# Criss-cross attention on one core: six projection items of the head stand beside every second column score pair

## Chip, cores and metric

The kernel runs on one core of a Trainium2 chip. The metric is the device time of one execution in microseconds, the median of several. One more execution was taken with the hardware profiler; all rows below come from it.

## What is computed

The reference, cut to what matters (x is 8 x 512 x 96 x 96, float32; q and k have 64 channels):

```python
q = einsum('bchw,oc->bohw', x, Wq) + bq      # k with Wk, bk; v with Wv, bv (512 channels)
eH = einsum('bchw,bcpw->bhwp', q, k)         # along the column, diagonal set to -inf
eW = einsum('bchw,bchp->bhwp', q, k)         # along the row
att = softmax(concatenate([eH, eW], axis=3), axis=3)
outH = einsum('bcpw,bhwp->bchw', v, att[..., :H])
outW = einsum('bchp,bhwp->bchw', v, att[..., H:])
return gamma * (outH + outW) + x
```

## The kernel before

The eight images ("batches") are worked in a pipeline of two: while the attention of batch b runs, the projections of batch b + 1 are made. Float32 products are made of three float16 ones (high x high, high x low, low x high).

**Items.** A batch's projections are cut into 36 blocks of 256 pixels, and each block into three items, 108 in all. Items with `sub` 0 and 1 are v for 128 pixels: twelve 512-column matmuls on TensorE (L1033 to L1035), the high half on ScalarE (`high_v`, L591), the low half on VectorE (`low_v`, L812), a store on ScalarE's queue. The item with `sub` 2 is q and k for 256 pixels: twelve 256-column matmuls, `evac_qk` on VectorE (L821), a copy on ScalarE (L607), a subtraction on GpSimd (L468), a store. Beside them ScalarE and VectorE split each loaded block of x into halves (`split_hi`, `split_lo`, L804), and ScalarE's queue loads the blocks of x, some two blocks ahead.

**A batch of attention.** Each engine has the same order written out by hand in its own `batch`:

1. head: `HEAD` = 20 items, while SyncE waits for the stores of the batch before and loads q and k (48 transfers, `load_qk`, L356 to L361), then the first two chunks of `x_next` (L343, two transfers each), then the first four loads of v (L368);
2. 24 score pairs, each of 8 strips: 12 of rows (`p < NP`), each with an item, and 12 of columns without one. A pair is 16 matmuls of 96 columns on TensorE (L1073, L1074), for columns also two of 384 columns that mask the diagonal (L1077); then maximum, scale and shift on VectorE (L848, L853, L857), exponentials on ScalarE (L639, L646), the sum of the even strips on VectorE (L839). The scores have two pairs of PSUM banks, so TensorE can be two pairs ahead. The row strips of q and k lie contiguous, the column strips step 96 float16 elements (192 bytes). TensorE does the item ahead of the pair's scores, ScalarE ahead of its exponentials, VectorE after its shift;
3. `STATS` = 6 items beside the joint maximum and factors;
4. 70 items beside transposes and the 192 groups of attention with v, and the residual and output.

Beside the pairs the input two batches on is read for its absolute maximum: 24 chunks (`see_next`), one after each pair, even ones on VectorE (L902), odd ones on ScalarE (L600). There are two buffers, so `load_next` of chunk c + 2 waits on SyncE until chunk c was read.

Batches 0 to 6 go through a loop with items; batch 7 has none. Ahead of the loop the 108 items of batch 0 are made alone.

Of the kernel before, what the change touches and what calls it, by code (L numbers as in the profile page):

```python
# [23 lines left out]
def criss_cross_attention(nc, x, wqkT, wvT, bqk, bv, gamma, out):  # L24
# [43 lines left out]
    V_OUT = 3  # L68

    QK_PIECES = 8  # L70
    HEAD = 20
    STATS = 6
    TURN = 10
    S_ITEMS = HEAD + NP + STATS
    T_ITEMS = ITEMS - S_ITEMS
    DEAL = (T_ITEMS - TURN) // 2
    assert T_ITEMS == 2 * DEAL + TURN
# [110 lines left out]
    with ExitStack() as ctx:  # L188
# [116 lines left out]
        def pair_at(p):  # L305
            return (ROW, p) if p < NP else (COL, p - NP)

        def scan_at_pair(p):
            return range(p * SCAN // PAIRS, (p + 1) * SCAN // PAIRS)

# [127 lines left out]
        @block.gpsimd  # L438
        def _(pool):
            pool.sem_inc(qk_ready, QK_READY0)  # L440
            pool.sem_inc(res_added, XR)
            nc.gpsimd.memset(ident[:, :], 0.0).then_inc(ident_zero, 1)
            nc.gpsimd.memset(diag_bf[:, :, :], 0.0).then_inc(ident_zero, 1)
            pool.wait_ge(ident_zero, 2)
            nc.gpsimd.affine_select(
                out=ident[:, :], in_=ident[:, :], compare_op=ALU.not_equal, fill=1.0, base=0,
                pattern=[[-1, L]], channel_multiplier=1,
            ).then_inc(consts_set, 1)
            nc.gpsimd.affine_select(
                out=diag_bf[:, :, :], in_=diag_bf[:, :, :], compare_op=ALU.not_equal, fill=MASKED, base=0,  # L450
                pattern=[[0, G], [-1, L]], channel_multiplier=1,
            ).then_inc(consts_set, 1)
            pool.wait_ge(consts_set, 2)
            nc.gpsimd.tensor_copy(ident_bf[:, :], ident[:, :]).then_inc(consts_set, 1)

            pool.wait_ge(consts_set, 3)
            pool.wait_ge(wmax_own_ready, 1)
            nc.gpsimd.partition_all_reduce(wmax[:, :], wmax_own[:, :], P, RMAX).then_inc(wmax_ready, 1)
            pool.wait_ge(wmax_ready, 1)

            def reduce_xmax(scan):
                wait_alone(pool, xmax_own_ready, scan + 1)
                nc.gpsimd.partition_all_reduce(xmax[:, :], xmax_own[:, :], P, RMAX).then_inc(xmax_ready, 1)
                wait_alone(pool, xmax_ready, scan + 1)

            def low_qk(m, n):
                pool.wait_ge(qk_hi_ready, m * NB + n + 1)
                nc.gpsimd.tensor_tensor(  # L468
                    qk_pair[n % 2][:, 1, :], qk_f32[:, :], qk_pair[n % 2][:, 0, :], ALU.subtract
                ).then_inc(qk_ready, 1)  # L470

            def item(m, i):
                n, sub = divmod(i, SUBS)
                if sub == 0 and n > 0:
                    low_qk(m, n - 1)
                if sub == PT and n == NB - 1:
                    low_qk(m, n)

            def normalise(b, j):
                o, h = strips_at(j)  # L480
                if j == 0:
                    wait_alone(pool, factors_ready, b + 1)
                if j == NG:
                    wait_alone(pool, factor_row_ready, b + 1)
                strips = prob[o][:, h * G:(h + 1) * G, :]
                nc.gpsimd.tensor_tensor(  # L486
                    strips, strips, factor[o][:, h * G:(h + 1) * G].unsqueeze(2).to_broadcast([L, G, L]), ALU.mult,
                ).then_inc(e_grp_ready, 1)

            def add_residual(b, g):  # L490
                tp, o, h, tt = group_at(g)
                px = slice(h // 2 * CH, (h // 2 + 1) * CH)
                pool.wait_ge(row_added, b * (GROUPS // 2) + row_number(g) + 1 + ONE0)
                n = chunk_number(g)
                pool.wait_ge(xr_loaded[n % XR], b * (CHUNKS // XR * 16) + (n // XR) * 16 + 16)
                nc.gpsimd.tensor_tensor(acc[tt][:, px], acc[tt][:, px], xr[n % XR][:, :], ALU.add).then_inc(  # L496
                    res_added, 1
                )

            def batch(b, items):  # L500
                LA = AHEAD + 2
                for k in range(HEAD):
                    if items:
                        item(b + 1, k)
                for p in range(NP):
                    if items:
                        item(b + 1, HEAD + p)
                for k in range(STATS):
                    if items:
                        item(b + 1, HEAD + NP + k)  # L510
                    if k == 4:
                        for j in range(2):
                            normalise(b, j)
                for j in range(2, LA):
                    normalise(b, j)
                for k in range(T_ITEMS if items else GROUPS):
                    if items:
                        item(b + 1, S_ITEMS + k)
                        if k == 4:
                            reduce_xmax(b + 2)  # L520
                    for g in groups_after(k, items):
                        tp, o, h, tt = group_at(g)
                        if tp == 0 and tt == 0:
                            for j in range(LA + 2 * (g // TT), min(LA + 2 * (g // TT) + 2, 2 * NG)):
                                normalise(b, j)
                        if g % HALF >= RES_LAG:
                            tp, o, h, tt = group_at(g - RES_LAG)
                            if o == ROW and h % 2:
                                add_residual(b, g - RES_LAG)
                        if g % HALF == HALF - 1:  # L530
                            for last in range(g - RES_LAG + 1, g + 1):
                                add_residual(b, last)

            reduce_xmax(0)
            for i in range(ITEMS):
                item(0, i)
                if i == PROLOGUE_SCAN + 2:
                    reduce_xmax(1)
            with pool.Fori(0, B - 1) as b:
                batch(b, True)  # L540
            batch(B - 1, False)

        @block.scalar
        def _(act):
# [123 lines left out]
            def batch(b, items):  # L668
                wait_alone(act, att_ready, b + 1)
                for k in range(HEAD):  # L670
                    if items:
                        item(b + 1, k)
                for p in range(PAIRS):
                    if items and p < NP:
                        item(b + 1, HEAD + p)
                    exp_pair(b, p)
                    if items:
                        for c in scan_at_pair(p):
                            if c % 2 == 1:
                                see_next(b + 1, c)  # L680
                for k in range(STATS):
                    if k == 2:
                        act.wait_ge(shift_ready, b + 1)
                        nc.scalar.activation(scaled[:, :, :], shift[:, :, :], ACT.Exp).then_inc(shift_exp, 1)
                    if items:
                        item(b + 1, HEAD + NP + k)
                for j in range(AHEAD):
                    high_parts(b, j)
                for k in range(T_ITEMS if items else GROUPS):
                    if items:  # L690
                        item(b + 1, S_ITEMS + k)
                    for g in groups_after(k, items):
                        tp, o, h, tt = group_at(g)
                        if tp == 0 and tt == 0 and g // TT + AHEAD < 2 * NG:
                            high_parts(b, g // TT + AHEAD)
                        if o == COL and tt == 0:
                            evacuate_column(b, g)
                if items:
                    split_hi(b + 2, 0)
# [15 lines left out]
        def _(dve):  # L715
# [228 lines left out]
            def batch(b, items):  # L944
# [7 lines left out]
                        item(b + 1, k)  # L952
                for p in range(PAIRS):
                    score_pair(b, p)
                    if items and p < NP:
                        item(b + 1, HEAD + p)
                    if p > 0:
                        sum_even(b, p - 1)
                    if items:
# [3 lines left out]
                for k in range(STATS):  # L963
# [8 lines left out]
                        if items:  # L972
                            see_all(b + 1)
                    if items:
                        item(b + 1, HEAD + NP + k)
                for j in range(AHEAD):
                    low_parts(b, j)
                for k in range(T_ITEMS if items else GROUPS):
# [44 lines left out]
        def _(pe):  # L1023
# [88 lines left out]
            def batch(b, items):  # L1112
# [1 line left out]
                    if items:  # L1114
                        item(b + 1, k)
                for p in range(PAIRS):
                    if items and p < NP:
                        item(b + 1, HEAD + p)
                    score_pair(b, p)
                for k in range(STATS):  # L1120
                    if items:
                        item(b + 1, HEAD + NP + k)
                    if k == 0:
                        pe.wait_ge(e_ready, (b + 1) * PAIRS + E0)
                        pe.wait_ge(esum_even, (b + 1) * PAIRS)
# [45 lines left out]
```

## Time and profile before

| | us |
|---|---|
| median of 3 runs | 4417.46 |
| lowest, highest | 4406.2, 4418.73 |
| the profiled execution | 4430.1 |
| its span | 4428.3 |
| TensorE busy in the span | 3545.5 (80%) |
| VectorE, ScalarE, GpSimd busy | 2586.0, 1875.7, 1246.6 |
| mean granted TensorE clock | 0.860 of full |

The span is what the profile shows, from the first to the last instruction; 1.8 us of the execution's time lie around it. Shares of busy time are means over stages with different limits, so the rows further down go stage by stage. "Granted clock" is the share of TensorE's full 2.4 GHz: 1.00, or 0.50, which is 1.2 GHz.

### The profile page before, as it was taken

The numbers are of one execution on the slowest core, as the hardware profiler recorded it, in microseconds if no ns is written. First come the engines' busy times: TensorE is split into PE (matmuls) and PEld (weight loads), VectorE is DVE, ScalarE is ACT, GpSimd is POOL, SyncE is SP. The second block draws the span as 40 slices with busy tenths as digits, with TensorE's granted clock in tenths as the row PEclk, the third lists the DMA queues.
The fourth block names the chain that finished last, engine by engine and source line by source line (L and its number), as shares of the span: only waits on it lengthen the run. The fifth ranks groups of instructions, "written<-read, shape, count | busy, mean of one in ns | idle before, by whom it ended". The sixth has DMA issues, their size and how long they took to land.

```text
span 4428.3 us, 97049 instructions
## 1 busy us (share of the span) xinstructions
PE 3545.5 (80%) x33624; PEld 2431.6 (55%) x33624; DVE 2586.0 (58%) x3802; ACT 1875.7 (42%) x3852; POOL 1246.6 (28%) x1075
## 2 busy tenths in 40 slices
PE   3987978778887887878977798878988778884865
PEld 1544755456564564645655466554755456563755
DVE  6546764477554774538745576455765477554643
ACT  1545634165241752427532474325634165242621
POOL 0000341404413044220433214240241404413333
PEclk9998799888898798997999879889799888996665
DMA  7958688986989779996899968899689986999399
GB/s 273 297 187 276 209 275 263 326 279 197 312 259 315 255 200 307 289 315 224 240 303 310 302 206 257 273 325 292 208 272 268 330 280 194 316 261 286 96 288 287
DMA packets 824051, 1179.35 MB, mean 266 GB/s; under 512 B 56560, under 2 KB 574192, under 8 KB 823536
## 3 DMA queue, kind: packets, MB, share of 16 engines
q1 hardware_dynamic: 509136, 831.94, 61.5%
q10 hardware_dynamic: 314400, 340.86, 24.0%
q8 instruction: 285, 4.67, 0.5%
q14 instruction: 230, 1.88, 0.1%
HBM read 832.83 MB, written 339.74 MB: 265 GB/s over the span
## 4 chain that ended last, share of the span: by engine, by line
issue 33%; DMA 26%; PE 21%; POOL 10%; DVE 4%; SPq 3%; ACT 2%; ACTq 1%; POOLq 0%; DVEq 0%
DMA xr<-x 23%; POOL acc L496 4%; PE banks L1033 4%; PE banks L1034 4%; PE banks L1035 4%; POOL prob_col L486 4%; PE banks L1107 3%; PE banks L1109 2%; PE banks L1108 2%; DMA v_in<-v_pixel_major 2%; POOL qk_pair L468 2%; SPq L377 1%; DVE floor L770 1%; PE banks L1085 1%; DMA x_first<-x 1%
## 5 line engine op out<-in xcount | busy, mean ns | idle before, releaser
L1033 PE MATMUL banks<-wv_hi,x_hi 128*128 128x512 f16 x2304 | 936.2, 406 | 247.9 <-DVE x_lo L804 247.8
L812 DVE SCALAR_TENSOR_TENSOR v_out<-banks,proj,v_out 128x512 f16<-128x512 f32 x576 | 431.2, 749 | 1076.7 <-ACT v_out L591 1075.8
L496 POOL TENSOR_TENSOR acc<-acc,xr 128x768 f32<-128x768 f32 x384 | 716.3, 1866 | 878.0 <-DMA xr<-x 700.5
L1034 PE MATMUL banks<-wv_lo,x_hi 128*128 128x512 f16 x2304 | 930.1, 404 | 0.0
L1035 PE MATMUL banks<-wv_hi,x_lo 128*128 128x512 f16 x2304 | 924.5, 401 | 0.0
L591 ACT ACTIVATE v_out<-banks,proj 128x512 f16<-128x512 f32 x576 | 390.8, 684 | 970.3 <-PE banks L1035 968.9
L468 POOL TENSOR_TENSOR qk_pair<-qk_f,qk_pair 128x256 f16<-128x256 f32 x288 | 202.6, 703 | 2034.4 <-ACT qk_pair L607 2027.2
L1107 PE MATMUL banks<-prob_row,v_in 96*128 96x96 f16 x3072 | 475.0, 217 | 309.9 <-DMA v_in<-v_pixel_major 259.9
L893 DVE SCALAR_TENSOR_TENSOR acc<-banks,att,acc 128x384 f32<-128x384 f32 x768 | 443.1, 609 | 266.6 <-PE banks L1109 265.9
L1033 PEld LDWEIGHTS banks<-wv_hi,x_hi 128*128 128x128 f16 x2304 | 237.6, 103 | 519.7 <-issue 314.7
L1107 PEld LDWEIGHTS banks<-prob_row,v_in 96*128 96x128 f16 x3072 | 318.8, 104 | 367.0 <-issue 229.6
L1107 PE MATMUL banks<-prob_col,v_in 96*128 96x96 f16 x3072 | 449.0, 212 | 79.9 <-ACT acc L663 38.5
L1109 PE MATMUL banks<-prob_row,v_in 96*128 96x96 f16 x3072 | 475.5, 217 | 0.0
L1108 PE MATMUL banks<-prob_row,v_in 96*128 96x96 f16 x3072 | 475.0, 217 | 0.0
L1073 PE MATMUL banks<-k_hi,q_both 128*96 128x96 f16 x1536 | 355.9, 289 | 122.1 <-ACT prob_row L646 73.1
L663 ACT ACTIVATE acc<-banks,gbv_col,att 128x384 f32<-128x384 f32 x384 | 385.8, 1022 | 158.1 <-PE banks L1109 126.8
L1108 PE MATMUL banks<-prob_col,v_in 96*128 96x96 f16 x3072 | 448.0, 211 | 0.0
L1109 PE MATMUL banks<-prob_col,v_in 96*128 96x96 f16 x3072 | 448.0, 211 | 0.0
L582 ACT ACTIVATE x_hi<-x_raw,proj 128x1024 f16<-128x1024 f32 x289 | 331.5, 1148 | 234.2 <-DMA x_raw<-x 102.9
L880 DVE TENSOR_SCALAR acc<-banks,att,gbv_col 128x384 f32<-128x384 f32 x384 | 358.1, 944 | 92.4 <-PE banks L1109 63.9
L804 DVE SCALAR_TENSOR_TENSOR x_lo<-x_raw,proj,x_hi 128x1024 f16<-128x1024 f32 x289 | 387.1, 1339 | 37.1 <-ACT x_hi L582 37.1
L1035 PEld LDWEIGHTS banks<-wv_hi,x_lo 128*128 128x128 f16 x2304 | 237.4, 103 | 311.7 <-issue 69.4
(104 smaller groups left out, 7055.4 us busy)
## 6 DMA issues: line engine op xcount, KB each, us to landing
v_in<-v_pixel_major SPq DMA_DIRECT2D x768, 384.0 KB, 7.1
x_raw<-x ACTq DMA_DIRECT2D x290, 512.0 KB, 6.9
x_next<-x SPq DMA_DIRECT2D x384, 384.0 KB, 3.7
v_pixel_major<-v_out ACTq DMA_DIRECT2D x576, 256.0 KB, 4.0
xr<-x SPq DMA_DIRECT2D x384, 384.0 KB, 9.5
out<-acc SPq DMA_DIRECT2D x384, 384.0 KB, 8.6
qk_halves<-qk_pair ACTq DMA_DIRECT2D x288, 128.0 KB, 4.1
x_first<-x SPq DMA_DIRECT2D x24, 768.0 KB, 9.0
```

The source lines that it names most:

```text
L496: nc.gpsimd.tensor_tensor(acc[tt][:, px], acc[tt][:, px], xr[n % XR][:, :], ALU.add).then_inc(res_added, 1)
L591: nc.scalar.activation(v_out[k][:, :, 0, :], bank[tile % 2][:, :].rearrange("p (t c) -> p t c", t=CT), ACT.Copy, scale=proj[:, EVAC_V:EVAC ...
L663: nc.scalar.activation(acc_strips[tt][COL][:, h * G:(h + 1) * G, :], out_bank[g % OUTS], ACT.Identity, scale=att[:, O_FACTOR:O_FACTOR + 1] ...
L804: nc.vector.scalar_tensor_tensor(out=x_lo[n % 2][:, :, :], in0=x_raw[n % 2][:, :, :], scalar=proj[:, SCALE_X:SCALE_X + 1], in1=x_hi[n % 2] ...
L812: nc.vector.scalar_tensor_tensor(out=v_out[tile % V_OUT][:, :, 1, :], in0=bank[tile % 2][:, :].rearrange("p (t c) -> p t c", t=CT), scalar ...
L893: nc.vector.scalar_tensor_tensor(out=a, in0=out_bank[g % OUTS], scalar=att[:, O_FACTOR:O_FACTOR + 1], in1=a, op0=ALU.mult, op1=ALU.add,).t ...
L1033: nc.tensor.matmul(dst, s_hi, m_hi, start=(t == 0), stop=False)
L1034: nc.tensor.matmul(dst, s_hi, m_lo, start=False, stop=False)
L1035: last = nc.tensor.matmul(dst, s_lo, m_hi, start=False, stop=(t == CT - 1))
L1107: nc.tensor.matmul(dst[:, g, :], v_hi, p_hi, start=True, stop=False)
L1108: nc.tensor.matmul(dst[:, g, :], v_hi, p_lo, start=False, stop=False)
L1109: last = nc.tensor.matmul(dst[:, g, :], v_lo, p_hi, start=False, stop=True)
```

## The change

Six of the head's items are taken from the head and put beside column pairs: one item at column pairs 13, 15, 17, 19, 21 and 23 of the 24. The order of the items stays; the row pairs now carry items 14 to 25 instead of 20 to 31, the column pairs 26 to 31, and the stage after them 32 to 37 as before. The same is done on all engines that run items (TensorE, ScalarE with its transfers, VectorE, GpSimd). SyncE's program is not touched.

```diff
-    HEAD = 20
+    HEAD = 14
     STATS = 6
     TURN = 10
-    S_ITEMS = HEAD + NP + STATS
+    S_ITEMS = HEAD + NP + NP // 2 + STATS
...
+        def item_at_pair(p):
+
+            if p < NP:
+                return HEAD + p
+            return HEAD + NP + (p - NP) // 2 if (p - NP) % 2 else None
...
                 for p in range(PAIRS):
                     score_pair(b, p)
-                    if items and p < NP:
-                        item(b + 1, HEAD + p)
+                    if items and item_at_pair(p) is not None:
+                        item(b + 1, item_at_pair(p))
...
                     if items:
-                        item(b + 1, HEAD + NP + k)
+                        item(b + 1, S_ITEMS - STATS + k)
```

The last two hunks are VectorE's; the other engines' have the same two replacements.

## Rows read from the trace of the kernel before

**Rows 1.** The page: the clock in 40 slices, tenths of full.

```profile
PEclk9998799888898798997999879889799888996665
```

**Rows 2.** Busy time by stretch: batch 1's head, row pairs, column pairs, attention.

```profile
core 0: us, PE busy (x) PEld busy (x) DVE busy (x) ACT busy (x) POOL busy (x), PEclk, DMA share, GB/s
863.00:918.00 55.00, 45.79 (x255) 24.07 (x254) 21.28 (x28) 18.99 (x27) 4.36 (x7) 0.97 0.98 310
918.00:971.60 53.60, 39.68 (x329) 25.25 (x328) 47.74 (x71) 43.51 (x135) 2.68 (x4) 0.90 0.85 280
971.60:1012.50 40.90, 39.23 (x202) 33.44 (x202) 35.27 (x52) 31.44 (x111) 0.00 (x0) 0.50 0.65 207
...
1033.00:1395.00 362.00, 296.27 (x3321) 206.83 (x3320) 202.39 (x297) 129.19 (x187) 141.28 (x115) 0.90 0.92 280
```

**Rows 3.** The same view, batch 2, TensorE's first to last column pair.

```profile
1505.20:1549.70 44.50, 42.28 (x216) 36.28 (x217) 38.70 (x57) 34.72 (x121) 0.00 (x0) 0.50 0.65 205
```

**Rows 4.** Timeline of TensorE, column pairs of batch 1: start, length, instruction.

```profile
982.47 0.47 PE L1073 MATMUL banks<-k_hi,q_both 128*96 128x96 f16 x1
982.77 0.34 PE L1074 MATMUL banks<-k_lo,q_both 128*96 128x96 f16 x1
982.93 0.34 PE L1073 MATMUL banks<-k_hi,q_both 128*96 128x96 f16 x1
...
986.00 0.47 PE L1073 MATMUL banks<-k_hi,q_both 128*96 128x96 f16 x1
```

**Rows 5.** Timeline of TensorE, items right after batch 1's column pairs.

```profile
1011.31 0.42 PE L1033 MATMUL banks<-x_hi,wqk_hi 128*128 128x256 f16 x1
...
1016.02 0.63 PE L1033 MATMUL banks<-wv_hi,x_hi 128*128 128x512 f16 x1
1016.44 0.63 PE L1034 MATMUL banks<-wv_lo,x_hi 128*128 128x512 f16 x1
...
1018.58 0.38 PE L1033 MATMUL banks<-wv_hi,x_hi 128*128 128x512 f16 x1
1018.79 0.38 PE L1034 MATMUL banks<-wv_lo,x_hi 128*128 128x512 f16 x1
```

**Rows 6.** First column pair of batch 1: clock of a stretch, then timeline.

```profile
966.80:967.30 0.50, 0.50 (x3) 0.50 (x4) 0.50 (x1) 0.50 (x1) 0.00 (x0) 1.00 1.01 344
...
967.08 0.34 PE L1074 MATMUL banks<-k_lo,q_both 128*96 128x96 f16 x1
967.24 0.34 PE L1073 MATMUL banks<-k_hi,q_both 128*96 128x96 f16 x1
```

**Rows 7.** Timeline of VectorE, batch 1: items 13 and 14, then pair 0.

```profile
898.67 0.74 DVE L812 SCALAR_TENSOR_TENSOR v_out<-banks,proj,v_out 128x512 f16<-128x512 f32 x1
...
920.25 1.74 DVE L902 TENSOR_REDUCE xmax_blk<-x_next 128x1 f32<-128x1536 f32 x1
```

**Rows 8.** SyncE's queue, batch 1: first q load; the first `x_next` loads.

```profile
870.21 0.53 SPq L356 DMA_DIRECT2D q_both<-qk_halves  x1
...
L343 SPq DMA_DIRECT2D x_next<-x x2: 357/362/367, 903.5 to 904.0; - x2
...
DMA to landing us min/median/max: 8.0/8.6/9.3
```

**Rows 9.** Batch 6: SyncE's first `x_next` loads, VectorE's first read of them.

```profile
L343 SPq DMA_DIRECT2D x_next<-x x2: 337/345/353, 3562.0 to 3562.5; - x2
...
DMA to landing us min/median/max: 7.8/8.3/8.8
...
3576.13 1.74 DVE L902 TENSOR_REDUCE xmax_blk<-x_next 128x1 f32<-128x1536 f32 x1
```

**Rows 10.** Timeline of VectorE, batch 0: items 13 and 19.

```profile
372.38 0.74 DVE L812 SCALAR_TENSOR_TENSOR v_out<-banks,proj,v_out 128x512 f16<-128x512 f32 x1
...
387.26 0.75 DVE L812 SCALAR_TENSOR_TENSOR v_out<-banks,proj,v_out 128x512 f16<-128x512 f32 x1 [0.32 <-ACT v_out L591]
```

More of the change, by code:

```diff
@@ L504, in batch @@
                         item(b + 1, k)
-                for p in range(NP):
-                    if items:
-                        item(b + 1, HEAD + p)
+                for p in range(PAIRS):
+                    if items and item_at_pair(p) is not None:
+                        item(b + 1, item_at_pair(p))
                 for k in range(STATS):
                     if items:
-                        item(b + 1, HEAD + NP + k)
+                        item(b + 1, S_ITEMS - STATS + k)
                     if k == 4:
@@ L673, in batch @@
                 for p in range(PAIRS):
-                    if items and p < NP:
-                        item(b + 1, HEAD + p)
+                    if items and item_at_pair(p) is not None:
+                        item(b + 1, item_at_pair(p))
                     exp_pair(b, p)
@@ L685, in batch @@
                     if items:
-                        item(b + 1, HEAD + NP + k)
+                        item(b + 1, S_ITEMS - STATS + k)
                 for j in range(AHEAD):
@@ L954, in batch @@
                     score_pair(b, p)
-                    if items and p < NP:
-                        item(b + 1, HEAD + p)
+                    if items and item_at_pair(p) is not None:
+                        item(b + 1, item_at_pair(p))
                     if p > 0:
@@ L974, in batch @@
                     if items:
-                        item(b + 1, HEAD + NP + k)
+                        item(b + 1, S_ITEMS - STATS + k)
                 for j in range(AHEAD):
@@ L1116, in batch @@
                 for p in range(PAIRS):
-                    if items and p < NP:
-                        item(b + 1, HEAD + p)
+                    if items and item_at_pair(p) is not None:
+                        item(b + 1, item_at_pair(p))
                     score_pair(b, p)
@@ L1121, in batch @@
                     if items:
-                        item(b + 1, HEAD + NP + k)
+                        item(b + 1, S_ITEMS - STATS + k)
                     if k == 0:
```

## Prediction, made before the changed kernel was run

> **What bounds the kernel now.** I read the page's slices first, then the busy time of each stretch of a batch, then single instructions. The slices of the granted TensorE clock [rows 1] show that it isn't full all the time, so each stage has to be looked at by itself. Batch 1 [rows 2] has four of interest: the head (55.0 us, DMA share 0.98), the twelve row pairs (53.6 us, VectorE busy 47.7), the twelve column pairs (40.9 us, TensorE busy 39.2 at granted clock 0.50) and the turn-and-attend stretch of 362 us (DMA 0.92). They follow one another, as one engine's order is the same in all stages; so a batch is the sum, and a us taken from a stage is a us of the span unless another queue holds the next stage back. There are seven batches with items (0 to 6); the eighth and the prologue are untouched.
>
> The head is held by transfers and, behind them, by SyncE's queue. The column pairs are held by TensorE: from the first column pair's start to the last one's end another batch has 44.5 us, TensorE busy 42.3, VectorE 38.7, ScalarE 34.7, all at clock 0.50 [rows 3]. One pair starts 3.53 us after the one before (982.47 and 986.00), its small matmuls 0.16 us apart [rows 4]. So the change puts work where TensorE has no room and takes it from where TensorE isn't the bound.
>
> **Column pairs: what is added.** Per batch six items, numbers 26 to 31: four of twelve 512-column matmuls (v) and two of twelve 256-column ones (q and k). At the low clock a 512-column matmul takes 0.42 to 0.43 us (1016.02 to 1016.44), a 256-column one half of that by its columns, 0.21; at the full clock 0.21 us and half [rows 5]. So a v item costs 5.1 us low and 2.6 high, a qk item 2.6 and 1.3. Six items: 25.6 us if the clock stays low, 13.0 at full clock. Of this the idle time of TensorE in the stage, 44.5 - 42.3 = 2.2 us [rows 3], is filled: +23.4 or +10.8. Between them: the v item of rows 5 came after the column pairs, at the low clock, and had it for its first six matmuls, until 1018.58, then the full one. That item costs 6 x 0.427 + 6 x 0.215 = 3.9 us. It began beside nothing but a qk item 2 us before; I take 4.4 for a v item between pairs, as its start can fall less well, and 2.5 for a qk item: 4 x 4.4 + 2 x 2.5 - 2.2 = +20.4.
>
> What do the pairs themselves gain if the clock rises? The trace has just three column matmuls at the high clock. The stretch 966.80 to 967.30 was granted 1.00, and in it the matmuls at 967.08 and 967.24 stand 0.16 us apart, the same as at 0.50 [rows 6]. So these strided reads don't go faster with the clock; only the two diagonal matmuls of a pair and its hand-overs can (some 0.3 of 3.53 us). I take 2 us a batch off: **+18.4**, range +13 to +23.4, times 7 = **+129 us** (+91 to +164). The Trainium skill ("SBUF — State Buffer", "Door 1: The DMA port swizzle") says that each access that goes to a new 16-byte line pays a penalty; the column strips step 192 bytes, so by that rule the pitch is set by the memory, and the trace's two starts agree. Were the pitch set by the clock, the sum would be that of rival A.
>
> VectorE and ScalarE take the items with them. In the head 20 items cost them 21.3 and 19.0 us [rows 2], 1.06 and 0.95 an item, so 6.4 and 5.7 us: 38.7 + 6.4 = 45.1 and 34.7 + 5.7 = 40.4, in a stage that TensorE makes 63 us long. Both are hidden; if TensorE were faster, VectorE would be next, at about 45 to 47. ScalarE's queue carries each item's transfers too (v and qk stores, a block load), moved along with it, from a stage with DMA share 0.98 to one at 0.65 [rows 2]: no cost. GpSimd's subtraction moves along and has nothing queued behind it that is late.
>
> **Head: what is removed.** Six items at its end. In batch 1 item 13 ends on VectorE at 899.4 (898.67 + 0.74), and the first row pair's VectorE work, which began when item 19 was done, is at its scan read (L902) at 920.25: with item 14 and pair 0's own 2.7 us between, so six items took some 18 us [rows 7]. But nothing on SyncE moves: its 48 loads of q and k go out from 870.21 on, the first loads of `x_next` at 903.5 and 904.0, and those land 8.0 and 9.3 us later, at 913.3 [rows 8]. (The first half of q and k, which pair 0 needs, is out by about 887 at that pace and no hindrance.) VectorE reads `x_next[0]` right in pair 0, ahead of pair 1, and stops there. So the gain is 920.3 - 913.3 = 7.0 us, not 18; VectorE waits from some 902 to 913, and TensorE and ScalarE, two pairs ahead, can do nothing more. Batch 6: 3562.5 + 8.8 = 3571.3 against 3576.13, 4.8 us [rows 9]. The six batches 1 to 6 read so give 7.0, 10.7, 9.7, 5.7, 8.0, 4.8, sum 45.9. In batch 0 SyncE isn't late (no stores ahead of it), and the full 388.0 - 373.1 = 14.9 us go [rows 10]. The landing itself can come sooner, as blocks of x and stores of v no longer stand before it: 0 to 4 us a batch; I take 1. **-67 us** (-61 to -91). `x_next[2]` waits for the read of `x_next[0]` as before and shifts with it. The row pairs stay VectorE's, 53.6 us, and the last stage starts from where it is put: no change.
>
> **Sum.** +129 - 67 = +62 us on the profiled execution's 4430.1 us, so 4492; the median of the runs shown is 4417.5, 0.3% lower, so the median becomes **4479 us**.
>
> **Rivals.** (A) *The full clock carries the pairs too*, pitch 0.16 to 0.08 us, a pair 1.77 us. TensorE then needs 12 x 1.77 + 13.0 = 34 us, VectorE's 45 becomes the bound and the stage stays at about 46.5, +2. Then 7 x 2 - 67 = -53: 4364 us, faster. For it: dense items do raise the clock [rows 5]. Against it: the two starts of rows 6, and that there are only these. It decides from the point where the column pitch falls under some 0.12 us. The Trainium skill ("TensorE: Matmul & The Clock Gate", "What's actually happening") holds that being busy releases the clock; here TensorE was busy 39.2 of 40.9 us at 0.50, so the rule as I read it doesn't carry this stage. (B) *The head's gain is larger and items ride warm*: landings 4 us sooner, -91, and the low end of the columns, +91 to +105: 4418 to 4432, no change to slightly slower. For it: head DMA at 0.98 is relieved. (C) *The clock stays low through all items*: +164 - 61 = +103, 4520 us. For it: the slow clock held through 40 us of busy TensorE. Against it: the v item of rows 5.
>
> **How the numbers follow.** Forecast (4440 to 4510) 0.62; A 0.13; B 0.10; C 0.15. Likeliest 4479. The range takes B and C in, up to 4525 for what the spread of runs adds, and down to 4415; A is left out, 0.13. Slower by over 0.3% (about what a measurement can tell from no change): forecast, C and half of B, and little less: 0.80. Same 0.07, faster 0.13.
>
> **What would show it.** In the changed kernel: the column stage 59 to 68 us instead of 44.5, TensorE busy nearly all of it, column pitch 0.16 us at either clock; VectorE idle about 10 us before the first L902 of batches 1 to 6, released by the DMA of `x_next`; row stage as it was. The prediction is wrong if the pitch halves at clock 1.00 (A), or if that wait is absent and the head is 18 us shorter everywhere.

## The result, and the profile after

The changed kernel takes 4468.36 us (median of 4 runs, 4463.32 to 4470.41) against 4414.15 us of the kernel before (4 runs): 1.0117 times as long, 95% interval 1.0099 to 1.0135. Its profiled execution took 4470.4 us, 4468.6 of them the span. The profiled execution of before was 16 us above its median, so the two traces differ by 40 us where the medians differ by 54.

Busy time by stretch in the changed kernel: batch 1's head, row pairs, column pairs, statistics, and then batch 2's column stage from TensorE's first column pair to its last. They answer to [rows 2] and [rows 3].

```profile
core 0: us, PE busy (x) PEld busy (x) DVE busy (x) ACT busy (x) POOL busy (x), PEclk, DMA share, GB/s
858.40:896.30 37.90, 32.63 (x191) 17.71 (x190) 15.17 (x19) 13.46 (x19) 4.49 (x5) 0.99 0.92 282
896.30:965.50 69.20, 44.92 (x332) 27.28 (x331) 47.78 (x70) 43.59 (x135) 2.68 (x4) 0.80 0.90 281
965.50:1024.40 58.90, 55.47 (x277) 42.56 (x275) 43.61 (x65) 40.23 (x130) 1.34 (x2) 0.78 0.57 188
1024.40:1040.40 16.00, 14.59 (x87) 8.17 (x88) 10.80 (x22) 6.84 (x13) 6.67 (x8) 1.00 0.47 152
1502.00:1559.30 57.30, 57.27 (x288) 45.06 (x289) 43.64 (x63) 40.13 (x129) 1.35 (x2) 0.77 0.65 211
```

The head fell from 55.0 to 37.9 us, and the row pairs grew from 53.6 to 69.2 with VectorE's work in them unchanged (47.74 and 47.78 us busy). The column stage is 57.3 us in place of 44.5, TensorE busy in all of it (57.27), at a mean clock of 0.77 in place of 0.50.

VectorE's reads of `x_next` in batch 1 [rows 7], in the timeline:

```profile
911.28 1.75 DVE L908 TENSOR_REDUCE xmax_blk<-x_next 128x1 f32<-128x1536 f32 x1 [12.61 <-DMA x_next<-x]
923.39 1.75 DVE L908 TENSOR_REDUCE xmax_blk<-x_next 128x1 f32<-128x1536 f32 x1 [3.38 <-DMA x_next<-x]
933.01 1.74 DVE L908 TENSOR_REDUCE xmax_blk<-x_next 128x1 f32<-128x1536 f32 x1
```

SyncE's queue there, in the timeline, and the landing of the two transfers that it issues at 901.1 and 901.7 [rows 8]:

```profile
902.96 0.33 SPq L349 DMA_DIRECT2D x_next<-x  x1
903.91 6.03 SPq L374 DMA_DIRECT2D v_in<-v_pixel_major  x4
913.19 0.89 SPq L349 DMA_DIRECT2D x_next<-x  x2
```

```profile
L349 SPq DMA_DIRECT2D x_next<-x x2: 342/350/358, 901.1 to 901.7; - x2
...
DMA to landing us min/median/max: 8.8/9.2/9.6
```

VectorE stands still for 12.6 us until the first chunk has landed at 911.3. It does so in each of batches 1 to 6 (9.5 to 13.8 us) and not in batch 0. Then it stands 3.4 us more for the third chunk, issued at 913.19, 3.3 us after the last of four loads of v, and landed at 923.4. In the kernel before, the third chunk of batch 1 is issued 9 us after the last of them and is waited for only 0.3 us:

```profile
906.03 7.07 SPq L368 DMA_DIRECT2D v_in<-v_pixel_major  x4
922.15 0.89 SPq L343 DMA_DIRECT2D x_next<-x  x2
```

```profile
929.30 1.75 DVE L902 TENSOR_REDUCE xmax_blk<-x_next 128x1 f32<-128x1536 f32 x1 [0.33 <-DMA x_next<-x]
```

The stages of every kernel, as the mean over batches 0 to 6, read from the timelines (the head from the end of VectorE's copy at the batch's start to its first pair, rows to its thirteenth, columns to the first transpose of the statistics, then to the first attention matmul, and to the next batch's copy; the copy itself, 0.2 to 1.8 us, is left out):

```
us a batch        head   rows  cols  stats last   sum
before            58.2   54.3  44.3  17.4  357.1  531.1
changed           39.4   67.3  58.3  16.5  355.4  536.9
head_to_turn      41.3   64.7  44.2  17.8  362.4  530.5
cols_from_turn    59.0   53.6  58.5  16.6  350.2  538.0
a_xfirst          41.5   64.4  58.8  16.2  356.2  537.2
a_vlate           38.6   66.9  58.3  16.7  354.7  535.2
a_xfirst_vlate    42.1   59.3  57.9  16.5  354.2  530.1
a_xfirst_v14      41.4   57.1  58.0  16.7  355.5  528.7
b_xfirst_vlate    59.2   57.1  44.1  17.2  356.8  534.4
b_xfirst_v14      59.9   53.3  48.2  16.8  356.4  534.8
b_xfirst_vend     59.8   53.3  44.1  17.6  355.0  529.8
turn_xfirst_vend  43.8   54.6  44.2  17.5  366.8  526.9
b_contig          58.4   53.9  43.2  17.4  355.5  528.4
a_contig          39.6   67.0  46.6  18.1  356.4  527.7
```

Head and rows together gave 5.8 us a batch, the columns cost 14.0. The last stage differs by 1.7 us, but single batches of the kernel before lie between 353 and 362 there, so that is not read as an effect. The statistics differ by 0.9 us. Batch 1's of the changed kernel were granted 1.00 throughout (above), where [rows 5] still show the low clock; that this is the reason was not tested.

### The profile page after: what moved, and what is told of

It reads as the page before. It is cut to its first block, busy times and chain, and to the rows that moved or that the text cites. A ratio compares the mean times of both kernels' runs of the same rounds, so it can differ in the third digit from the quotient of the medians.

```text
span 4468.6 us, 97056 instructions
## 1 busy us (share of the span) xinstructions
PE 3583.3 (80%) x33624; PEld 2463.7 (55%) x33624; DVE 2588.0 (58%) x3802; ACT 1876.2 (42%) x3852; POOL 1249.7 (28%) x1075
## 4 chain that ended last, share of the span: by engine, by line
issue 34%; DMA 27%; PE 20%; POOL 10%; DVE 3%; SPq 3%; ACT 2%; ACTq 1%; POOLq 0%; DVEq 0%
DMA xr<-x 23%; POOL acc L502 4%; PE banks L1039 4%; PE banks L1040 4%; PE banks L1041 4%; POOL prob_col L492 4%; DMA v_in<-v_pixel_major 3%; PE banks L1113 2%; PE banks L1115 2%; PE banks L1114 2%; POOL qk_pair L474 2%; SPq L383 1%; DVE floor L776 1%; DMA x_first<-x 1%; SPq L388 1%
## 5 line engine op out<-in xcount | busy, mean ns | idle before, releaser
L1039 PE MATMUL banks<-wv_hi,x_hi 128*128 128x512 f16 x2304 | 957.9, 416 | 212.4 <-DVE x_lo L810 211.9
L1040 PE MATMUL banks<-wv_lo,x_hi 128*128 128x512 f16 x2304 | 952.2, 413 | 0.0
L1041 PE MATMUL banks<-wv_hi,x_lo 128*128 128x512 f16 x2304 | 943.1, 409 | 0.0
L1113 PE MATMUL banks<-prob_row,v_in 96*128 96x96 f16 x3072 | 484.7, 219 | 286.9 <-DMA v_in<-v_pixel_major 229.6
L1115 PE MATMUL banks<-prob_row,v_in 96*128 96x96 f16 x3072 | 484.9, 219 | 0.0
L1114 PE MATMUL banks<-prob_row,v_in 96*128 96x96 f16 x3072 | 484.7, 219 | 0.0
```

Source lines behind the costliest of these rows:

```text
L1039: nc.tensor.matmul(dst, s_hi, m_hi, start=(t == 0), stop=False)
L1040: nc.tensor.matmul(dst, s_hi, m_lo, start=False, stop=False)
L1041: last = nc.tensor.matmul(dst, s_lo, m_hi, start=False, stop=(t == CT - 1))
L1113: nc.tensor.matmul(dst[:, g, :], v_hi, p_hi, start=True, stop=False)
L1114: nc.tensor.matmul(dst[:, g, :], v_hi, p_lo, start=False, stop=False)
L1115: last = nc.tensor.matmul(dst[:, g, :], v_lo, p_hi, start=False, stop=True)
```

## Experiments

**SyncE's order.** My theory was that the order of SyncE's queue, not the transfers as a whole, keeps back what the shorter head gives. Names beginning with a_ start from the changed kernel, with b_ from the kernel before.

`a_xfirst_vlate`: two chunks of `x_next` first (in `load_qk`, after the waits for the stores), the v loads with their waits later.

```diff
+                if items:
+                    for c in range(NXT):
+                        load_next((b + 2) % B, b + 1, c)
                 for piece in range(QK_PIECES):
...
-                if items:
-                    for c in range(NXT):
-                        load_next((b + 2) % B, b + 1, c)
...
-                for n in range(VU):
-                    load_v(b, n)
...
                 for p in range(PAIRS):
...
+                    if p == 3:
...
+                        for n in range(VU):
+                            load_v(b, n)
```

> The changed kernel, with SyncE's order altered: the first two chunks of x_next are loaded ahead of the 48 loads of q and k, and the first four loads of v after the fourth pair's load of x_next. Theory 1 (SyncE's order holds back what the shorter head gives): VectorE's 9.5 to 13.8 us wait before its first read of x_next in batches 1 to 6 goes, and most of the 3.4 us before the second; x_next[2] now leaves right behind the q and k loads, 44 us after the batch's start where it was 55. Head and rows together about 10 us a batch shorter, so some 60 us less than the changed kernel: 4400 to 4420. Rival (the transfers as a whole, share 0.98 in the head, hold head and rows): 4460 to 4470, the wait only moves to x_raw.

Measured: 4431.86 us (10 runs), 1.0034 times before (1.0015 to 1.0052); the changed kernel's own run gave 4468. VectorE's reads in batch 1:

```profile
906.56 1.74 DVE L909 TENSOR_REDUCE xmax_blk<-x_next 128x1 f32<-128x1536 f32 x1
918.51 1.75 DVE L909 TENSOR_REDUCE xmax_blk<-x_next 128x1 f32<-128x1536 f32 x1 [1.86 <-DMA x_next<-x]
...
940.57 1.75 DVE L909 TENSOR_REDUCE xmax_blk<-x_next 128x1 f32<-128x1536 f32 x1 [3.93 <-DMA x_next<-x]
```

The 12.6 us wait is gone, as theory 1 said, and head and rows take 101.4 us in place of 106.7: the rows lost 8.0 us, but the head, which now has the `x_next` loads ahead of q and k, grew by 2.7. The total is 12 us above my range. Besides the longer head a new wait came up: 3.7 us a batch (mean of six) before a later chunk, behind the v loads in their new place.

`a_vlate`: only the v loads moved.

```diff
-                for n in range(VU):
-                    load_v(b, n)
                 for p in range(PAIRS):
...
+                    if p == 3:
...
+                        for n in range(VU):
+                            load_v(b, n)
```

> The changed kernel, only the four v loads moved behind the fourth pair's x_next load. Theory 1: the first wait (for x_next[0]) stays as it is, about 11 us; x_next[2], issued when x_next[0] was read, lands in 4 to 7 us where it took 10 behind the v loads, so the second wait goes: 3 us a batch, 4445 to 4455. Rival (x_next[2] is late because all transfers are, not because of those four): no change, 4468.

Measured: 4460.37 us (4 runs). In batch 1:

```profile
914.27 1.75 DVE L909 TENSOR_REDUCE xmax_blk<-x_next 128x1 f32<-128x1536 f32 x1 [12.67 <-DMA x_next<-x]
922.92 1.74 DVE L909 TENSOR_REDUCE xmax_blk<-x_next 128x1 f32<-128x1536 f32 x1
932.54 1.74 DVE L909 TENSOR_REDUCE xmax_blk<-x_next 128x1 f32<-128x1536 f32 x1
943.74 1.75 DVE L909 TENSOR_REDUCE xmax_blk<-x_next 128x1 f32<-128x1536 f32 x1 [2.68 <-DMA x_next<-x]
```

The second wait did come from the four v loads: without them ahead it is 0 in all six batches. But it was in good part moved, not removed (3.2 us a batch before a later chunk in place of 4.1), so 8 us came where I expected 13 to 23.

`a_xfirst`: only the two chunks moved.

```diff
+                if items:
+                    for c in range(NXT):
+                        load_next((b + 2) % B, b + 1, c)
                 for piece in range(QK_PIECES):
...
-                if items:
-                    for c in range(NXT):
-                        load_next((b + 2) % B, b + 1, c)
```

> The changed kernel, only the two first x_next chunks moved ahead of q and k. Theory 1: the first wait goes (0 us before the first read), but x_next[2] still leaves behind 48 q/k loads and four v loads, some 53 us after the batch's start, and lands at about 60; the second read then waits 8 to 10 us in place of 3.4. Net 3 to 5 us a batch: 4435 to 4450. Rival: 4468.

Measured: 4461.32 us (4 runs). In batch 1:

```profile
900.10 1.74 DVE L908 TENSOR_REDUCE xmax_blk<-x_next 128x1 f32<-128x1536 f32 x1
921.64 1.75 DVE L908 TENSOR_REDUCE xmax_blk<-x_next 128x1 f32<-128x1536 f32 x1 [11.98 <-DMA x_next<-x]
```

The wait went from the first read to the second, at 11.3 us (mean of six), a little more than expected. The median is 7 us lower, below what I gave and within the spread of this kernel's four runs (4446.83 to 4476.51); in the traces head and rows gain 0.8 us a batch. As long as 48 q and k loads and the v loads are ahead of the third chunk, VectorE waits in one place or another.

`b_xfirst_vlate`: the same order in the kernel before (the edit of `a_xfirst_vlate`).

> The kernel before with the same new order on SyncE as in a_xfirst_vlate, as the control. Theory 1: with 20 items in the head x_next[0] was always there 5 to 11 us early, so nothing is to be had but the waits of 0.3 us: 4405 to 4418. Rival (the new order is good in itself, by less contention in the head): as much faster as in the changed kernel, 4355 to 4375.

Measured: 4452.2 us (4 runs), 1.0077 times before. I missed this: with 20 items in the head nothing was to be gained, but the new place of the v loads costs a 4.1 us wait a batch in the rows (57.1 us in place of 54.3). It also shows what theory 1 means for the change itself. Under this order the change makes the kernel faster, 4431.9 against 4452.2 us; under the old order it makes it slower. The sign hangs on a queue that the change doesn't touch, though part of it here is what this order costs the kernel before.

**Each part alone.** `head_to_turn`: the head at 14, the six items in the last stage.

```diff
-    HEAD = 20
+    HEAD = 14
```

> The kernel before with the head at 14 items and the six put into the last stage (76 items there instead of 70), none at the column pairs: the head part of the change alone. Theory 1 (the shorter head is worth some 6 us a batch, as SyncE's x_next loads then hold VectorE; a column stage of 44.5 us stays 44.5): head and rows 106 to 107 us as in the changed kernel, -40 us in all; the last stage, at DMA share 0.92, pays 8 to 13 us a batch for six items, +56 to +90. Total 4430 to 4465. Rival (the head's six items were on the path with their full 18 us): head and rows -18 us a batch, total 4350 to 4380.

Measured: 4432.07 us (10 runs, 4415.87 to 4445.33), 1.0035 times before. Head and rows 106.0 us, columns 44.2, the last stage +5.3 us, less than I had worked out from the transfers.

`cols_from_turn`: the changed kernel with the head back at 20, the column items out of the last stage.

```diff
-    HEAD = 14
+    HEAD = 20
```

> The changed kernel with the head back at 20 items; its six column items come out of the last stage (64 there instead of 70): the column part of the change alone. Theory 1: head and rows as before (112.5 us), column stage 58 us as in the changed kernel (+13.6 a batch, +95), last stage 8 to 13 us a batch shorter (-56 to -90): 4420 to 4455, and its difference to before plus that of head_to_turn makes about the +54 us of the whole change. Rival (the column stage is only long because items come late from a head that is short): column stage under 50 us.

Measured: 4481.0 us (4 runs), 1.0145 times before. The column stage is 58.5 us behind a long head too, so the rival falls; the items cost there what they cost in the changed kernel. Batch 1's stage:

```profile
980.30:1039.20 58.90, 58.90 (x288) 45.66 (x289) 43.60 (x63) 40.14 (x129) 1.35 (x2) 0.73 0.63 206
```

The last stage gave back 6.9 us a batch and not 8 to 13, which is at least 8 of the 26 us by which the total is above my range; the rest is open. In the traces the parts add up: -0.6 and +6.9 us a batch, together +6.3, against +5.8 for the whole change. In the medians they don't add as well (+14 and +63, together +77, against +54); the profiled execution of `head_to_turn` was at the low end of its ten runs. What these 23 us are stays open.

**The reads of the column pairs.** `b_contig` and `a_contig`: TensorE reads row strips in the column pairs.

```diff
-                        qs, kh, kl = q_strips[o][:, strip, :], k_hi_strips[o][:, strip, :], k_lo_strips[o][:, strip, :]
+                        qs, kh, kl = (z[ROW][:, strip, :] for z in (q_strips, k_hi_strips, k_lo_strips))
```

> The kernel before, with TensorE's column pairs reading the contiguous row strips of q and k in place of the column strips that step 192 bytes (so the column scores are computed from the wrong strips; same instructions, sizes and order otherwise). Theory 1: the 0.163 us pitch is the strided read's, and falls to 0.08 (low clock) or 0.045; a pair then takes TensorE about 2 us, VectorE (38.7 us busy in the stage) sets the pace: column stage 40 to 42 us instead of 44.5, total 4385 to 4400. Rival (the pitch comes of something else, such as the weight loads' size): 0.163 stays, 4418.

Measured: 4399.33 us (10 runs), 0.9963 times before. TensorE in batch 2's column pairs, and the stage's busy time:

```profile
1499.66 0.28 PE L1074 MATMUL banks<-k_lo,q_both 128*96 128x96 f16 x1
1499.74 0.28 PE L1073 MATMUL banks<-k_hi,q_both 128*96 128x96 f16 x1
...
1503.47 0.31 PE L1073 MATMUL banks<-k_hi,q_both 128*96 128x96 f16 x1 [1.93 <-ACT prob_col L646]
```

```profile
1495.20:1538.00 42.80, 25.19 (x216) 19.34 (x217) 38.16 (x57) 33.18 (x115) 0.00 (x0) 0.51 0.66 210
```

The pitch fell from 0.163 to 0.080 us at the low clock, as theory 1 said, and TensorE's busy time from 42.3 to 25.2 us. Yet this stage lost only 1.7 us and the mean of seven 1.1, less than expected. From pair to pair the seven stages still take 3.73 us on the mean, against 3.76 before. So TensorE was never alone in setting the pace of the kernel before. With two buffers of scores, a pair waits for the exponentials of the pair two earlier. The timeline of before shows that at the hand-over of [rows 4], where the next pair starts at 986.00:

```profile
985.43 0.52 ACT L646 ACTIVATE prob_col<-prob_col 96x384 f32<-96x384 f32 x1
```

Why nothing more came, the waits of batch 2's column stage in `b_contig` show in part:

```profile
DVE xmax_blk L902 <- DMA x_next<-x: 2.4, 2, 1.4
DVE nmax L848 <- PE banks L1077: 1.4, 2, 0.7
```

Over batches 0 to 6 VectorE waits 1.3 us a stage for TensorE, where it waited 4.9 in the kernel before, but 2.6 for `x_next`, where it waited 0.2. Batch 7 has the same pairs without items and without reads of `x_next`. There the strides do count, from the first column pair's start to the last one's (the kernel before, then `b_contig`):

```profile
4103.80:4142.50 38.70, 37.19 (x199) 33.41 (x200) 23.61 (x42) 23.89 (x99) 0.00 (x0) 0.50 0.00 1
4083.90:4113.60 29.70, 21.25 (x199) 16.34 (x199) 23.71 (x44) 23.83 (x99) 0.00 (x0) 0.61 0.01 1
```

So some 9 of the 21 us that `b_contig` gains come from batch 7. In the other seven the distance stays where it was, and what they have and batch 7 has not is these reads on VectorE and ScalarE and the waits for their transfers.

> The changed kernel with the same contiguous reads in the column pairs (wrong strips there too). Theory 1: TensorE has room, the items fit beside VectorE's 45 us: column stage 45 to 49 us instead of 58, total 4385 to 4405, so against b_contig the change costs nothing measurable (head and rows -6 a batch, columns +5 to +7). Rival (six items in the column pairs cost 13 us a batch whatever the reads): column stage 53 to 56, total 4435 to 4450.

Measured: 4386.71 us (10 runs), 0.9942 times before. The column stage of batch 2 is 44.8 us long with the six items in it:

```profile
1477.70:1522.50 44.80, 34.09 (x289) 22.58 (x290) 40.64 (x61) 37.05 (x118) 1.34 (x2) 0.83 0.76 245
```

With contiguous reads six items cost 3.4 us a batch in the columns (46.6 against 43.2) in place of 14.0, and the change would have made the kernel 0.3% faster (4386.7 against 4399.3 us) with the head's limit still in place. At the high clock the pitch is 0.045 us here:

```profile
1491.19 0.21 PE L1079 MATMUL banks<-k_hi,q_both 128*96 128x96 f16 x1
1491.24 0.21 PE L1080 MATMUL banks<-k_lo,q_both 128*96 128x96 f16 x1
1491.28 0.21 PE L1079 MATMUL banks<-k_hi,q_both 128*96 128x96 f16 x1
```

So the 14 us are in the main the price of the strided reads. They leave TensorE so little idle time that an item's work is added to the stage, where with contiguous strips it fits into TensorE's waits.

**A version that beats both.** `a_xfirst_v14`: `a_xfirst_vlate` with the v loads in the column stage.

```diff
-                    if p == 3:
+                    if p == 14:
```

> The changed kernel with x_next's first two chunks ahead of q and k, as in a_xfirst_vlate, and the four v loads behind the x_next load of the fifteenth pair, in the column stage (DMA share 0.65). Theory 1: the 3.7 us that VectorE waited for later chunks in a_xfirst_vlate go too (the v loads stood before one), 20 to 25 us less than its 4432: 4405 to 4415. Rival (those 3.7 us come of all transfers of the row stage): 4432.

Measured: 4410.46 us (12 runs), 0.9981 times before (0.9968 to 0.9993). As expected, the 3.7 us are gone: in the rows VectorE waits for no chunk after the second (for that one still 2.3 us a batch). Head and rows are 98.5 us, 8.2 less than in the changed kernel.

`b_xfirst_v14`: the same order in the kernel before.

> The kernel before with that same order on SyncE. Theory 1: its row stage loses the 4.1 us waits that b_xfirst_vlate had, and is back at some 54 us, perhaps 53: 4405 to 4420. With a_xfirst_v14 it gives what the change is worth when SyncE doesn't hold it back: head and rows 10 to 14 us a batch shorter, columns 13.6 longer, so within 25 us of each other. Rival (loading x_next first costs the head): 4440 and more.

Measured: 4448.85 us (6 runs), a miss, and 38 us from `a_xfirst_v14` where I had said within 25. The rows are at 53.3 us as expected, but the columns went from 44.3 to 48.2. The waits of batch 2's column stage (who, for whom, us in total, times, longest):

```profile
PEld banks L1074 <- ACT prob_col L647: 11.0, 10, 3.6
...
DVE xmax_blk L903 <- DMA x_next<-x: 5.2, 2, 3.8
```

The v loads delay `x_next` there too. In `a_xfirst_v14` the column stage is no longer than in the changed kernel (58.0 and 58.3 us), as TensorE is busy with the items anyway: the same four loads cost 4 us in one kernel and nothing in the other.

`turn_xfirst_vend`: `head_to_turn`, x_next first, v behind the last x_next load; `b_xfirst_vend` is the same order with 20 items in the head. Against `b_xfirst_v14`, `turn_xfirst_vend` with `HEAD = 14` besides:

```diff
-                    if p == 14:
+                    if p == PAIRS - 1:
```

> head_to_turn (14 items in the head, the six in the last stage, none at column pairs) with x_next's first two chunks loaded ahead of q and k, and the four v loads behind the last x_next load. Theory 1: head and rows 98 us a batch as in a_xfirst_v14 (106 in head_to_turn), columns 44.5, last stage 362: 523 to 525 us a batch against 531 of before, -45 to -60 in all: 4360 to 4375, the fastest. Rival (the v loads come too late for the last stage, or the last stage takes back what the head gives): 4410 to 4430.

Measured: 4382.84 us (8 runs), 0.9928 times before (0.9904 to 0.9952), the fastest of all. Batch 2's head, rows and TensorE's column stage:

```profile
1387.70:1431.00 43.30, 36.66 (x190) 18.62 (x189) 15.12 (x21) 13.58 (x19) 2.67 (x4) 0.87 0.94 304
1431.00:1484.90 53.90, 39.79 (x329) 25.02 (x328) 47.66 (x69) 43.50 (x135) 2.67 (x4) 0.87 0.83 276
1480.10:1524.50 44.40, 42.18 (x216) 36.25 (x217) 38.62 (x57) 34.60 (x121) 0.00 (x0) 0.50 0.65 204
```

Head and rows 98.4 us, columns as before. The last stage took 366.8 us, 4.4 more than in `head_to_turn`, so the total is 8 us above my range. The late v loads are not waited for at the stage's start: in every batch the four have landed 9 to 13 us before the first attention matmul. What the 4.4 us are stays open.

> The kernel before with that SyncE order, as the control. Theory 1: head 60, rows 53.3, columns 44.5 (the v loads no longer stand in them, which cost b_xfirst_v14 4 us a batch), so 4415 to 4425: the new order is worth nothing at 20 items in the head. Rival (it is the order alone that makes turn_xfirst_vend fast): the same time as that.

Measured: 4422.92 us (12 runs), 1.0016 times before (0.9995 to 1.0037): the order alone is worth nothing, as theory 1 said.

## Why the prediction was right, and where it missed

The direction and the size were right: +62 us forecast for the sum, 4479 us for the median; +54 and 4468 came. Two terms were off in opposite directions, by 31 and 26 us, so part of the agreement is luck. The two terms as measured make +57; in the traces the stages forecast as unchanged took some 18 us less.

*The column stage*, forecast +18.4 us a batch (13 to 23.4), measured +14.0. Of its steps:

- Items: 4 x 4.4 + 2 x 2.5 = 22.6 us forecast. TensorE's time on items in the changed kernel's column stages is 19.9 to 22.3, mean 21.5. That the clock rises within v items and falls between them held in the main: in these seven stages 27 of 40 rises fall into a v item, 27 of 33 falls into a pair.
- The pitch of the strided matmuls, for which I had two starts at the high clock: it stands. 39 of the changed kernel's 96 column pairs began and ended at clock 1.00, with the same median pitch of 0.163 us as the low ones. A stretch of clock 1.00 and starts in it:

```profile
968.20:969.60 1.40, 1.40 (x10) 1.38 (x10) 1.33 (x1) 0.77 (x3) 0.00 (x0) 1.00 0.94 283
```

```profile
968.31 0.34 PE L1080 MATMUL banks<-k_lo,q_both 128*96 128x96 f16 x1
968.48 0.34 PE L1079 MATMUL banks<-k_hi,q_both 128*96 128x96 f16 x1
968.64 0.34 PE L1080 MATMUL banks<-k_lo,q_both 128*96 128x96 f16 x1
```

  The Trainium skill's rule ("SBUF — State Buffer", "Door 1: The DMA port swizzle") that each access to a new 16-byte line pays agrees with it, and with 0.080 and 0.045 us for contiguous strips, where the clock does count. The matmul's moving operand (k) and its weights (q) both step 192 bytes, and the edit takes both strides away, so which of the two sets the pitch is not shown.
- The mis-sized term: "I take 2 us a batch off" for pairs that go faster. I took the 3.53 us from pair to pair for TensorE's own work. It holds waits too. A pair takes TensorE 3.34 us at the low clock and 2.96 at the high one once nothing is waited for (medians of 20 and 39 pairs), 3.04 on the mean, against 3.70 with all waits before. Twelve pairs so give back 7.9 us: 4.3 in waits, where I had counted 2.2, and 3.6 by the clock, where I had counted 2. In this the statement that the column pairs "are held by TensorE" was only half of it: VectorE and ScalarE, handed two score buffers in turn, held them just as closely. `b_contig` shows it, where TensorE's work fell from 42.3 to 25.2 us and the distance from pair to pair stayed.

*Head and rows*, forecast -67 us in all, measured -5.8 x 7 = -41. The step on the first read was right: up to the start of that read the changed kernel gains 15.6 us in batch 0 and 4.0 to 11.1 in the others, 62.6 in all (forecast 14.9 and 4.8 to 10.7 plus 1 each), and VectorE's wait of about 11 us is there. The step that failed is "`x_next[2]` waits for the read of `x_next[0]` as before and shifts with it". In batch 1 it takes 10.2 us to land in place of 7.1 (7.6 to 11.9 in all seven, 4.2 to 9.3 before), as SyncE now issues it 3 us after the v loads and not 9 (batches 1 to 6: 2.2 to 3.3, before 6.9 to 12.6). From the first read to the second the seven batches take 86.6 us in place of 65.0, so 21.6 us were lost. `a_vlate` shows the cause. (The upper bound of this term, -91, doesn't follow from its parts either: 14.9 + 45.9 and 4 us in six batches make 85.)

That VectorE and ScalarE had room in the column stage held (43.6 and 40.1 us busy of 57.3, forecast 45.1 and 40.4), as did the untouched row work (47.78 us busy); but "row stage as it was" did not, 67.3 us in place of 54.3, as VectorE's waits stand in it.

Of the rivals, (C), items at the low clock throughout, is ruled out by the mean clock of 0.77. (B)'s larger gain in the head didn't come. (A)'s outcome, a column stage of some 46.5 us and a faster kernel, came only when the strides were taken away (46.6 us in `a_contig`): it was the right rival, and the pitch was what decided.

## What to carry to other kernels

When work is moved out of a stage that has room to shrink, look first at what the next stage takes from a queue that the move doesn't touch, and read when that lands, for the second and third item as well as the first. Where an engine seems full, time its loop with the others before taking the distance between its pieces for its own work: added work can fill the hand-overs. The price of a piece of work belongs to the place: six items cost 14 us beside strided scores, 5 in the last stage and 3 beside contiguous ones.

## What was not expected of the hardware

TensorE's matmuls whose moving operand and weights step 192 bytes go at 0.163 us per 96 columns at either clock, and a stage made of them stays at 0.50 though TensorE is busy for 42.3 of 44.5 us [rows 3]. The same instructions on contiguous strips take 0.080 us low and 0.045 high. So there the higher clock buys almost nothing: 3.34 to 2.96 us a pair, all of it outside the strided matmuls. That the strides keep the clock down is not shown: `b_contig`'s column stage, with TensorE busy for 25.2 of 42.8 us, was granted 0.51.
